# PSUM split by consumer: two double places for score tiles, three single ones for transposed scores by head

**Profiler page.** The page is one execution under the profiler, slowest core; times in us unless marked ns, Lnnn a source line. Parts: engine busy times, 40 slices in busy tenths (PEclk is TensorE's granted clock), DMA queues, the critical chain, the costliest instruction groups (busy, mean ns, idle before and its releaser), DMA issues.

```text
span 277.3 us, 4478 instructions; the slowest of 8 cores (274.3 to 277.3 us)
## 1 busy us (share of the span) xinstructions
PE 184.1 (66%) x1670; PEld 140.2 (51%) x1670; DVE 179.1 (65%) x412; ACT 118.6 (43%) x187; POOL 84.2 (30%) x86
## 2 busy tenths in 40 slices
PE   0000001341884985798988785869998997999994
PEld 0000001341582762333433432439997996999993
DVE  4999999999777478867888485413487324422221
ACT  5200299001131262256676476745244472434440
POOL 5000000000383999700000011004367233454452
PEclk9999999999997597559999999998999999999999
DMA  5899200000787080000000000004233000733101
GB/s 109 225 329 344 80 0 0 2 5 2 101 195 272 28 308 8 3 1 6 0 5 2 2 4 0 0 30 148 61 113 94 20 2 4 228 115 113 59 1 57
DMA packets 8757, 21.32 MB, mean 77 GB/s; under 512 B 1184, under 2 KB 4992, under 8 KB 8352
## 3 DMA queue, kind: packets, MB, share of 16 engines
q1 hardware_dynamic: 8224, 20.48, 23.9%
q10 hardware_dynamic: 512, 0.56, 1.5%
HBM read 13.82 MB, written 0.84 MB: 53 GB/s over the span
## 4 chain that ended last, share of the span: by engine, by line
PE 50%; DVE 13%; issue 6%; ACT 4%; POOL 1%; DVEq 0%; ACTq 0%
PE ring L1040 8%; PE ring L1041 7%; PE ring L1042 7%; PE ring L1097 6%; DVE m_neg L924 6%; PE av_ps L1112 5%; PE side L1040 2%; PE av_ps L1041 2%; PE av_ps L1042 2%; PE side L1042 2%; PE av_ps L1040 2%; PE side L1041 2%; ACT probs L763 2%; DVE stats L792 1%; PE ring L1048 1%
## 5 line engine op out<-in xcount | busy, mean ns | idle before, releaser
L989 POOL TENSOR_TENSOR act_l<-gated,act_h 128x384 fp32r<-128x384 f32 x36 | 38.2, 1062 | 60.7 <-ACT act_h L720 60.6
L924 DVE TENSOR_REDUCE m_neg<-ring 128x2 f32<-128x768 f32 x48 | 44.6, 952 | 10.5 <-PE ring L1097 10.3
L812 DVE TENSOR_TENSOR gated<-gated,gates 128x384 f32<-128x384 f32 x32 | 19.3, 602 | 47.3 <-ACT gated L709 40.4
L1097 PE MATMUL ring<-QK 64*128 64x384 f32 x192 | 38.2, 460 | 12.3 <-issue 4.2
L763 ACT ACTIVATE probs<-ring 128x768 f32<-128x768 f32 x48 | 36.5, 817 | 21.8 <-PE ring L1097 18.4
L547 PE MATMUL kps<-ZR,GR 128*32 128x32 f32 x256 | 7.3, 242 | 57.4 <-DVE mark L518 57.4
L1097 PEld LDWEIGHTS ring<-QK 64*128 64x128 f32 x192 | 18.5, 211 | 38.5 <-issue 14.4
L547 PEld LDWEIGHTS kps<-ZR,GR 128*32 128x32 f32 x256 | 6.8, 155 | 57.8 <-issue 47.7
L1040 PE MATMUL ring<-dn_h,act_h 128*128 128x256 f32 x108 | 30.6, 283 | 0.0
L1041 PE MATMUL ring<-dn_l,act_h 128*128 128x256 f32 x108 | 30.4, 281 | 0.0
L1042 PE MATMUL ring<-dn_h,act_l 128*128 128x256 f32 x108 | 30.2, 280 | 0.0
(11 more groups left out here) (191 smaller groups left out, 439.6 us busy)
## 6 DMA issues: line engine op xcount, KB each, us to landing
gates<-gate_dram SPq DMA_DIRECT2D x16, 384.0 KB, 3.6
up_raw<-in_w_up SPq DMA_DIRECT2D x1, 2304.0 KB, 17.9
dn_raw<-in_w_down SPq DMA_DIRECT2D x1, 2304.0 KB, 23.1
QK<-pad SPq DMA_DIRECT2D x2, 768.0 KB, 11.6
QK<-qk_h SPq DMA_DIRECT2D x8, 192.0 KB, 2.9
QK<-qk_h SPq DMA_DIRECT2D x4, 384.0 KB, 3.0
QK<-qk_l SPq DMA_DIRECT2D x8, 192.0 KB, 2.9
ws_raw<-in_w_small SPq DMA_DIRECT2D x1, 1040.0 KB, 11.1
```

The lines of the kernel that those rows point to most:

```text
L812: dve.tensor_tensor(gated[:, u % 3, :], gated[:, u % 3, :], gates[at % GATE_RING][:, q % 2, :], ALU.mult) \
L924: read(dve.tensor_reduce(m_neg[b][:, n % NT, n // NT // PART, :, n // NT % PART], psum(what, n, b).rearrange("p (e n) -> p e n", e=2)[:, : ...
L989: pool.tensor_tensor(act_l[:, u % 3, :], gated[:, u % 3, :], act_h[:, u % 3, :].bitcast(f32), ALU.subtract).then_inc(lo_done, 1)
L1097: ins = pe.matmul(psum(what, n, b)[:, e * BANK:e * BANK + TOK], left[rows_e], right[rows_e, p, :], start=True, stop=True)
```

**Timings so far.**

| | before |
|---|---|
| median of 3 runs | 281.45 us (279.91 to 282.35) |
| profiled execution, its time | 279.54 us |
| span of its slowest core (core 7) | 277.3 us |
| spans of the 8 cores | 274.3 to 277.3 us |
| mean granted TensorE clock | 0.938 to 0.950 |
| busy, core 7: PE, DVE, ACT, POOL | 184.1, 179.1, 118.6, 84.2 us |

**Reference program.**

```python
h = jnp.concatenate([tok_ref(...), txt], axis=1)                 # (16, 384, 256)
x = layernorm(h) + pos_encoding
Q, K, V = (proj(W, b) for W, b in ((Wq, bq), (Wk, bk), (Wv, bv)))  # (16, 16 heads, 384, 16)
logits = jnp.einsum('bhqd,bhkd->bhqk', Q, K) / scale * scale_matrix
attn = jax.nn.softmax(logits, axis=-1)                           # needs the maximum of each query row
out = jnp.einsum('bhqk,bhkd->bhqd', attn, V)
x = x + out @ Wo.T + bo
h = h + normalised(x) * gamma + beta
h = h + experts(layernorm(h))
```

**Patch.** PSUM's three double places and one single one become two double places (`wide`, for `s`, `v`, `oT`, `wo`, `hT`) and three single ones (`narrow`, for `st`, `o`, `mT`, the projections and the small products), each set with its own turn. A turned score tile is now one head's, so `st` has twice as many steps of half the size, and ACT takes the exponential of one head at a time. The maxima go in four parts for a batch element, not two; DVE splits them into high and low before the transpose, so that one transpose of 16 rows, one copy and one DMA carry both. LAG goes from 20 to 12. The rows of QK that are constant were filled by a DMA of a pattern (`pad`); now ACT writes zeros on the query side and GpSimd ones on the key side, ahead of the rows that overwrite most of them. The warm-up matmuls write to `av_ps`. The start of ORDER and of `aside` is rearranged for these steps.

```diff
-COPIES, HI_ROW, LO_ROW = 4, 3, 7
+COPIES, MAX_ROW, MAX_APART = 4, 3, 32
-PARTS = 2
+PARTS = 4
-LAG = 20
+LAG = 12
-    turned = [("st", n, b) for b in range(BATCH) for n in range(ROUNDS)]
+    turned = [numbered("st", 2 * ROUNDS, b)[2 * n:2 * n + 2] for b in range(BATCH) for n in range(ROUNDS)]
-    put(0, 1, steps("xT0 xT1 q0 k0 q1 k1 v bo hb", 1))
+    put(0, 1, steps("zero0 zero1", 1))
+    put(1, 2, steps("q0 k0 q1 k1", 1))
+    put(15, 1, steps("v", 1))
+    put(12, 1, steps("bo hb", 0) + steps("bo hb", 1))
...
-            at = QUARTER * (2 * b + h + 1)
-            put(at, 1, [("mT", h, b), ("mh", h, b), ("ml", h, b)])
+            at = QUARTER * (PARTS * b + h + 1)
+            put(at - 1, 1, [("ms", h, b), ("mT", h, b), ("mh", h, b)])
...
-ORDER = steps("pad", 0) + steps("pad", 1) + warm(8) + steps("ln1 pos xT0 xT1", 0) + warm(4) + steps("ln1", 1)
-ORDER += steps("q0 k0 q1 k1 wl v", 0) + steps("pos", 1) + steps("bo hb", 0)
+ORDER = steps("zero0 zero1 one0", 0) + warm(8) + steps("ln1", 0) + steps("one1", 0)
+ORDER += steps("pos xT0 xT1", 0) + warm(4) + steps("ln1", 1)
+ORDER += steps("q0 k0", 0) + steps("pos", 1) + steps("q1 k1 exp wl", 0) + steps("one0 one1", 1)
+ORDER += steps("v", 0) + steps("xT0 xT1", 1)
...
-ROUND, SIDE = 3, 3
-ACC = (2, 0)
+WIDE, NARROW = 2, 3
+APART = WIDE + NARROW
+ACC = (0, 1)
...
-        elif what in ("o", "mT"):
-            place = SIDE
         else:
-            place, turn = turn % ROUND, turn + 1
+            place = WIDE + turn[1] % NARROW if narrow else turn[0] % WIDE
+            turn[narrow] += 1
...
-        ring = ps("ring", [P, ROUND, 2 * BANK])
-        side, av_ps = ps("side", [P, BANK]), ps("av_ps", [P, BANK])
-        up_ps = (side, av_ps)
+        wide, narrow = ps("wide", [P, WIDE, 2 * BANK]), ps("narrow", [P, NARROW, BANK])
+        av_ps = ps("av_ps", [P, BANK])
+        up_ps = (narrow[:, NARROW - 1, :], av_ps)
...
-                    if what == "pad":
-                        sp.dma_start(QK[b][HI_ROW:P:COPIES, :, :, :].rearrange("p a s n -> p a (s n)").bitcast(f32),
-                                     pad.bitcast(f32).unsqueeze(1).to_broadcast([P // COPIES, PAIRS, 2 * TOK])) \
-                            .then_inc(pad_in[b], 16)
-                    elif what == "k":
+                    if what == "k":
+                        sp.wait_ge(q_zero, b * KT + n + 1)
+                        sp.wait_ge(k_one, b * KT + n + 1)
...
+                    elif what == "zero":
+                        zeros = ident[:, 0:1].unsqueeze(2).to_broadcast([P, PAIRS // KT, TOK])
+                        act.activation(pairs_of(b, n, QSIDE), zeros, ACT.Copy, scale=0.0).then_inc(q_zero, 1)
...
+                        if n >= 2:
+                            act.wait_ge(max_stored[n - 2], 16 * (b + 1))
+                        elif b:
+                            act.wait_ge(max_stored[PARTS - 2 + n], 16 * b)
+                        read(act.activation(max_rows[n % 2], psum("mT", n, b)[0:4 * PART, 0:TOK], ACT.Copy),
+                             "mT", n, b, 2)
                     elif what == "st":
                         full(act, what, n, b)
-                        r = b * ROUNDS + n
-                        if r >= NP:
+                        r, e = b * ROUNDS + n // 2, n % 2
+                        if r >= NP and e == 0:
                             act.wait_ge(av_done, (r - NP) // 2 + 1)
-                        read(act.activation(probs[:, r % NP],
-                                            psum(what, n, b).rearrange("p (e n) -> p e n", e=2)[:, :, 0:TOK],
-                                            ACT.Exp), what, n, b, 2)
+                        read(act.activation(probs[:, r % NP, e, :], psum(what, n, b)[:, 0:TOK], ACT.Exp), what, n, b, 2)
...
-                    elif what == "ml":
-                        half(dve, "mT", n, b)
-                        read(dve.tensor_tensor(max_l[n], psum("mT", n, b)[0:2 * PART, 0:TOK],
-                                               max_h[n].bitcast(f32), ALU.subtract), "mT", n, b)
+                    elif what == "ms":
+                        for r in range(NT * PART * (n + 1) - WIDE, NT * PART * (n + 1)):
+                            drained(dve, "s", r, b)
+                        high, lower = (m_split[b][:, n, :, :, part] for part in range(2))
+                        dve.tensor_copy(high.bitcast(f32r), m_neg[b][:, n]).then_inc(max_high, 1)
+                        dve.wait_ge(max_high, b * PARTS + n + 1)
+                        dve.tensor_tensor(lower, m_neg[b][:, n], high, ALU.subtract).then_inc(max_low, 1)
...
+                    elif what == "one":
+                        pool.memset(pairs_of(b, n, KSIDE).bitcast(f32), 1.0).then_inc(k_one, 1)
...
                     elif what == "st":
-                        if n % (NT * PART) == 0:
-                            pe.wait_ge(max_stored[n // (NT * PART)], 32 * (b + 1))
-                        k = n // 2
-                        p, i = 2 * (k // NT) + n % 2, k % NT
-                        scores(what, n, b, p, QK[b][:, p, KSIDE, i * P:(i + 1) * P], QK[b][:, :, QSIDE, :])
+                        n_pair, e = divmod(n, 2)
+                        if n % (2 * NT * PART) == 0:
+                            pe.wait_ge(max_stored[n_pair // (NT * PART)], 16 * (b + 1))
+                        k = n_pair // 2
+                        p, i = 2 * (k // NT) + n_pair % 2, k % NT
+                        free(what, n, b)
+                        done(score(what, n, b, 0, QK[b][:, p, KSIDE, i * P:(i + 1) * P], QK[b][:, :, QSIDE, :], p, e),
+                             what, n, b)
```

More of the change, by code:

```diff
@@ L148, in attention @@
                 if 0 <= turn < 2 * ROUNDS:
-                    out += [turned[turn]]
+                    out += turned[turn]
             else:
@@ L165 @@
 ORDER += weave(FFN[:LATER], after_attention(1)) + steps("gates", 1) + FFN[LATER:]
-ROUND, SIDE = 3, 3
-ACC = (2, 0)
+WIDE, NARROW = 2, 3
+APART = WIDE + NARROW
+ACC = (0, 1)
 FFN_FROM = ORDER.index(("F", 0, 0))
 def places():
-    found, used, turn = {}, [0, 0, 0, 0], 0
+    found, used, turn = {}, [0] * (APART + 1), [0, 0]
     for at, (what, n, b) in enumerate(ORDER):
-        if what not in ("st", "o", "xT", "q", "k", "s", "v", "oT", "wo", "hT", "lT", "logit", "mT", "gT"):
+        if what in ("s", "v", "oT", "wo", "hT"):
+            narrow = False
+        elif what in ("st", "o", "xT", "q", "k", "lT", "logit", "mT", "gT"):
+            narrow = True
+        else:
             continue
         if at > FFN_FROM:
-            place = 1
-        elif what in ("o", "mT"):
-            place = SIDE
-        else:
-            place, turn = turn % ROUND, turn + 1
+            place = APART
+        else:
+            place = WIDE + turn[1] % NARROW if narrow else turn[0] % WIDE
+            turn[narrow] += 1
         found[what, n, b] = (place, used[place])
@@ L191, with fusion_kernel @@
 PLACE, PLACE_USES = places()
-def fusion_kernel(nc, ssm, c_ri, log_dt, txt, rby, qk_bias, rows, freq, w_up, w_down, w_small, ident_c, pad_c, out):
+def fusion_kernel(nc, ssm, c_ri, log_dt, txt, rby, qk_bias, rows, freq, w_up, w_down, w_small, ident_c, out):
     f32, f32r, i32 = mybir.dt.float32, mybir.dt.float32r, mybir.dt.int32
@@ L569, in fusion_kernel @@
         v_aug = [sb(f"v_aug{b}", [P, NT, HEADS, 32]) for b in range(BATCH)]
-        max_h, max_l = ([sb(f"max_{part}{h}", [2 * PART, TOK], f32r)[:, :] for h in range(PARTS)] for part in "hl")
+        max_rows = [sb(f"max_rows{h}", [4 * PART, TOK], f32r)[:, :] for h in range(2)]
         l_t, gate_t = sb("l_t", [EXPERTS, TOK])[:, :], sb("gate_t", [EXPERTS, TOK])[:, :]
@@ L577, in fusion_kernel @@
         veps, rstd = sb("veps", [P, NT]), sb("rstd", [P, NT])
-        m_neg = [sb(f"m_neg{b}", [P, NT, PARTS, 2, PART]) for b in range(BATCH)]
+        m_neg = [sb(f"m_neg{b}", [P, PARTS, NT, 2, PART]) for b in range(BATCH)]
+        m_split = [sb(f"m_split{b}", [P, PARTS, NT, 2, 2, PART]) for b in range(BATCH)]
         o_rec = sb("o_rec", [P, NT * 4])
@@ L583, in fusion_kernel @@
         top8, found = sb("top8", [P, NT, 8]), sb("found", [P, NT, 8])
-        ring = ps("ring", [P, ROUND, 2 * BANK])
-        side, av_ps = ps("side", [P, BANK]), ps("av_ps", [P, BANK])
-        up_ps = (side, av_ps)
-        place_full, place_drained = ([sem(f"place_{what}{n}") for n in range(4)] for what in ("full", "drained"))
+        wide, narrow = ps("wide", [P, WIDE, 2 * BANK]), ps("narrow", [P, NARROW, BANK])
+        av_ps = ps("av_ps", [P, BANK])
+        up_ps = (narrow[:, NARROW - 1, :], av_ps)
+        place_full, place_drained = ([sem(f"place_{what}{n}") for n in range(APART + 1)] for what in ("full", "drained"))
         x_ready, xab_ready, hb_ready = (sem(n) for n in ("x_ready", "xab_ready", "hb_ready"))
@@ L594, in fusion_kernel @@
         centred, h2_normal = sem("centred"), sem("h2_normal")
```

(79 more changed lines are left out.)

19 lines of the change are left out of this document (3 added, 16 removed).

**Effect.** Slower: a run takes 9.1% more time than it did.

| | before | changed kernel |
|---|---|---|
| median of 4 runs | 281.9 us (279.91 to 282.75) | 307.99 us (304.42 to 309.09) |
| ratio to before, 95% interval | | 1.0913 (1.0844 to 1.0981) |
| profiled execution: time, span of the slowest core | 279.54, 277.3 us | 304.42, 302.5 us |
| spans of the 8 cores | 274.3 to 277.3 us | 286.5 to 302.5 us |
| first score matmul | 86.67 us | 83.90 us |

The kernel is slower by 26 us, and nearly all of it lies in attention. It starts 2.8 us earlier and ends 22.8 us later.

What follows compares the result with a forecast made beforehand. It took no engine as full for long in attention: DVE limits first, then the shared ring, with DVE nearly idle last. Terms -3 - 7 - 2 + 3 + 1 = -8 us gave 273 us, range 265 to 281 us.

Steps and rivals of the forecast that it cites:

- What bounds attention: Attention, 86.67 to about 185 us: DVE limits its first part, the shared ring's wait round the middle; DVE nearly idle at end.
- Fill by DMA gone, about 3 us: Before the first score: zeros and ones written on idle ACT and GpSimd take about 3 us off a 4.18 us wait.
- LAG 12, about 7 us: Attention: 8 rounds leave the head, 8 leave the tail, 8 more run overlapped; about 7 us saved.
- Separate places, 2 us back: Attention: DVE and ACT served independently; 2 us back of their 9.1 and 18.4 us waits for PE's score tiles.
- Exponentials by halves, 8 us more of ACT and 1 us of the path: Attention on ACT: 48 exponentials of 817 ns become 96 of about 0.49 us, mostly off the path; costs perhaps 1 us.
- The experts don't change: After attention, from 185 us: the experts keep their time.
- the transposes (3 us): Attention on PE: four more transposes of maxima, 3 matmuls of 336 ns each, cost about 3 us with their waits.
- The way to the other side: Attention's middle: PE waits for ACT's last freed place, second norm stalls PE; about 285 us; chance of slower 0.12.

**Why the prediction was wrong.**

The forecast was 273 us, faster; the kernel took 308 us, slower. The main cause is two costs of about 15 us each. The first is a DVE instruction of 12 numbers a partition that waited 11 to 15 us while GpSimd worked through a row of subtractions; with GpSimd's work spread out, the kernel took 291.84 us in place of 307.99. The second is the division of PSUM itself (with the exponentials by halves that came with it); with the shared ring back, it went from 306.8 to 291.66 us with that wait in place, and from 291.84 to 276.89 us without it.

- **What bounds attention** (DVE in the head, the order of places in the middle, DVE idle in the tail): the rows say so, and no run speaks against it.
- **Fill by DMA gone, about 3 us.** Held at the start: the first score matmul came at 83.90 us, not 86.67. The first reduce came 1.5 us earlier (85.67, not 87.21 us), as other DVE work stood ahead of it.
- **LAG 12, about 7 us.** The direction held. In the divided kernel LAG 20 in place of 12 cost 11 to 13 us (318.15 us in its one undisturbed run, against 305.05 to 307.06 us). In the shared ring it was not tried alone. There the fill, LAG and quarters together, which my terms put at -3 - 7 + 3 = -7 us, gave -4.7 us (276.89 against 281.59 us), with GpSimd's work spread out as well.
- **Separate places, 2 us back: this is the step that failed first.** I forecast that places of their own would let DVE and ACT be served independently, and named TensorE's order only as a limit on the gain. It was a loss. The order puts the turned tiles ahead of the score tiles, and with three single places, enough for one and a half rounds, TensorE stands before the fourth turned tile of a step while the score tiles behind it have free places. The ring let one score tile through before that wait. And `o` and `mT`, which had a place apart, now came into the set with the tightest turn: steps (two rounds) with one of them grew from about 2.57 to 3.25 us, and 18 rounds at full clock from 23.4 to 27.6 us. DVE waited more for TensorE, not less: 10.6 us against 4.1 us from 115 to 150 us, both with GpSimd's work spread out. Only ahead of that did the divided kernel lead, by 1 to 3 us at about 115 us, which is the size of the forecast gain. The whole, with the halves, measured 15 us the wrong way; about 4 us of that go with the lower clock of the tail, by an estimate from two cores of one execution.
- **Exponentials by halves, 8 us more of ACT and 1 us of the path.** ACT was busy with them for 40.5 us, not 36.5: 4 us more, as they overlap. What they cost the path is part of the 15 us and was not measured alone; a step's four halves take ACT 0.13 us more than its two wholes.
- **The experts don't change.** They took 94.0 us, not 91.6; with the shared ring back 91.5 us. A small miss.
- **The split of the maxima: a term that was missing.** I priced the transposes (3 us) and gave DVE's new copy and subtraction nothing. By their own work that was right, 0.17 us each. But both read SBUF only, where the old one read PSUM, and the first two of the eight splits fall among GpSimd's 22 us of subtractions (11.3 and 11.0 us in the trace). One copy of the two waited, 11.2 us on six cores and 15.2 us on one; this term measured 15 to 16 us, not 0. What would have shown it was there: GpSimd is busy for 10.00 of 10 us from 105 to 115 us before, in a row that the prediction quotes for DVE and TensorE; it called GpSimd idle for the time ahead of the first score and didn't ask about it later.
- **The way to the other side** that I gave (285 us) named the waits for ACT's last freed place, which the trace shows in the second cost, but saw nothing of the first; it got too low a chance (0.12) and too small a size.

The Trainium skill bears on the first cost: "SBUF — State Buffer", section "Who interferes with whom", has it that a copy in DVE's two-port modes contends with GpSimd, and that a DVE instruction with two inputs in SBUF contends with a GpSimd instruction that reads SBUF, while one with at most one such input and outside those modes doesn't. The traces fit it: 11.17 us for the copy (in which mode it ran isn't shown), 14.31 us for the maximum of two SBUF inputs, 0.54 us for the one that reads PSUM and SBUF. The page also says that the loser waits until the other's instruction finishes. The short waits agree with that: 0.35 us on one core, 1.18 us, and 0.43 to 1.01 us for a copy added to the kernel before, each less than one subtraction of about 1.24 us. The long ones don't: 11.17 us outlasted nine instructions in a row, and the measurement decides.

What stays open: what makes such a wait last for one of GpSimd's instructions or for the whole row, on the same core and in the same kind of row. Nor was the low clock of the tail (28.4 us at 0.56 against 24.5 us at 0.79 for the same program) held fixed in any run, so its share of the second cost is an estimate. And it isn't tried whether more single places for the turned tiles, or a score tile ahead of the fourth turned one, would mend the division.

**What to carry to other kernels.**

Before a small vector instruction is put on the path, look at what GpSimd does at that time, and where the instruction's inputs lie: one with an input from PSUM passed in 0.54 us where all-SBUF ones took 5.6 to 15.2 us on most cores. Or leave gaps in GpSimd's row: with them the longest took 0.18 us. When a shared ring of buffers is divided by consumer, an engine that issues in order still couples the parts: count the places against what is issued in a row, and keep short side products (transposes that wait for another engine) out of the set with the tightest turn. (The shared ring with its side place mended both at once; neither was tried alone.) When two parts of a change are suspected, run the square of both: here it showed two costs of 15 us that add up, where undoing only one would have left a kernel that is still slower than before.

**What was not expected of the hardware.**

- A DVE instruction that normally takes 0.17 us waited through the rest of GpSimd's row of work, 5.6 to 15.2 us, and in three traces (11.17, 14.31 and 8.81 us) ended within 0.1 us of the row's end. But a copy added to the kernel before, inside such a row, took 0.43 to 1.01 us on all eight cores, and the same copy 8 to 10 us later took 5.6 to 9.0 us on seven of them. By the same program some cores escape (0.35 us and 0.26 us on one core of eight in two kernels), which gave a comparison within one execution: 286.5 against 294.7 to 302.5 us, and 274.5 against 282.0 to 284.1 us.
- The low clock came a second time. Before, attention had it in its first part alone (0.63 at 105 to 115 us, 0.52 in the next 10 us), where DVE is the limit; in the changed kernel it lies there too (0.50) and came again at 175 to 215 us (0.56 to 0.59), where TensorE's weighing of a step takes 1.51 us in most places and not 0.85 us. Ahead of that TensorE was called 7.9 to 8.5 of 10 us busy, against 8.3 to 9.1 from 125 to 155 us before, with 57 to 65 matmuls begun in 10 us and not 67 to 73. What lets it fall isn't shown. With GpSimd's work spread out, two cores of one execution ran the same tail in 28.4 us at a clock of 0.56 and in 24.5 us at 0.79.
